# Four tiles per loop body, seven single-row fields in four tiles instead of six, and two offset buffers per queue

## The chip, the cores and the metric

The kernel runs on one core of one Trainium2 chip. The time is the device time of one execution in microseconds; runs are compared by their medians. GpSimd is POOL in the profile, the vector engine DVE, the matrix engine PE, the scalar engine ACT, the sync engine SP. "ACTq" and "SPq" are the instructions that those two engines' sequencers carry out themselves, here above all the starting of DMAs.

## The reference

A DeepFM recommender over 16384 samples with 39 fields of 26000 values each. Each field's value picks a row of 64 numbers (and one linear weight) from a table:

```python
idx = x + OFFSETS[None, :]
sv = jax.nn.sigmoid(sparse_var * 15.0); sv = jnp.where(sv > 0.001, sv, 0.0)
embed_x = emb_table[idx] * sv                       # [16384, 39, 64]
trans = jnp.einsum('bfi,foi->bfo', embed_x, Wt) + bt
sum_f = trans.sum(axis=1)
fm = 0.5 * jnp.sum(sum_f * sum_f - (trans * trans).sum(axis=1), axis=-1, keepdims=True)
lin = lin_table[idx].sum(axis=1) + lin_bias
h = embed_x.reshape(B, -1)                          # then three layers of width 400, each
h = jax.nn.relu((h @ W + b) * (BN_INV * g) + be)
y = jax.nn.sigmoid(lin + fm + h @ Wout + bout)
```

## The kernel before

The samples are cut into 128 tiles of 128, one sample per partition. For every tile and field one table row (65 floats: embedding and linear weight) has to come to each partition. The rows of two tiles fit in `rows` (two slots, tile t in slot t % 2). A tile's 39 fields form five chunks of eight (the last has seven).

Rows come in two ways. GpSimd gathers one field of a tile, 128 rows, with one indirect DMA (`gather`, L238), its row numbers taken from `index`. The two queues SP and ACT fetch the rest one row at a time, a plain DMA of 260 bytes whose address is in a register (`fetch_block`, L184): SP the rows of partitions 0 to 63, ACT those of 64 to 127. `HW_FIELDS` says which fields go this way: the last field (38) in slot 0, the last two (37 and 38) in slot 1. So GpSimd has 38 gathers in an even tile and 37 in an odd one, 75 in a pair, and each queue 192 rows in a pair. Both belong to chunk 4, the last.

The byte offsets of the single rows are worked out at the start for the whole run (L456, L458), stored to `hw_index` (L208) and loaded back pair by pair as a list into one buffer per queue, `stage[q]` (`load_stage`, L172). From there a register read (L179) takes 32 offsets, and 32 DMAs follow; this makes a block. The list of the next pair is loaded behind the last row of a pair, and waited for at the head of the next turn of the loop (L220 on SP, L556 on ACT).

PE waits for a chunk's rows, transposes them (L272), and multiplies them with the first layer's weights and the fields' transforms (L282, L284). DVE scales and copies the transposes (L363), sums up (L369, L375) and then works out the chunk's row numbers for two tiles later, which also says that the slot's chunk is free: it raises `gather_ready` by one (L386). GpSimd waits for that ahead of each chunk (L254, L255); the queues wait for it ahead of each tile, for chunk 4 (L217, L218 and L223). The hidden layers of the tile before are woven into a tile's chunks. After the last tile its hidden layers follow, the sigmoid of all logits on ACT (L564) and one store by SP (L228).

All loops turn once per pair of tiles: SP and ACT 63 times after a first pair written out, GpSimd 63 times after a first pair (L249), PE and DVE 63 times after tile 0, with tile 127 written out.

Of the kernel before, what the change touches and what calls it, by code (L numbers as in the profile page):

```python
# [29 lines left out]
REGS = 32  # L30
# [3 lines left out]
HW_FIELDS = ((F - 1,), (F - 2, F - 1))  # L34
HW_LIST = [(slot, f) for slot in range(2) for f in HW_FIELDS[slot]]
HW_N = len(HW_LIST) * HALF
# [4 lines left out]

C_ID, C_OFF, C_COEF, C_HW, C_END = 0, P, P + F, P + F + PARTS, P + F + PARTS + 2 * HW_N

# [5 lines left out]

def deepfm_kernel(nc, table, hw_table, rx, rx_hw, consts, gate, gate_row, w1, wt, bt, bt_col, w2, w3, gain, bias, beta,  # L50
# [3 lines left out]
    HW_PAIRS = rx_hw.shape[0]  # L54
    HW_BYTES = hw_table.shape[0] * ROW_BYTES
    assert TILES % 2 == 0 and TILES >= 6 and HW_PAIRS == TILES // 2 + 1

    ctx = ExitStack()
    with ctx:
# [14 lines left out]
        hw_raw = sb("hw_raw", [HW_PAIRS, 2 * HW_N], I32)  # L74
        hw_scaled = sb("hw_scaled", [HW_PAIRS, 2 * HW_N], I32)
        hw_offset = sb("hw_offset", [HW_PAIRS, 2 * HW_N], I32)
        stage = [sb(f"stage{q}", [1, HW_N], I32) for q in range(2)]
# [39 lines left out]
        hw_base = const_sb[0:HW_PAIRS, C_HW:C_HW + 2 * HW_N]  # L117
# [16 lines left out]
        stage_in = [sem(f"stage_in{q}") for q in range(2)]  # L134
        rows_in = [[sem(f"rows_in{s}_{c}") for c in range(CHUNKS)] for s in range(2)]
        hw_rows_in = [[sem(f"hw_rows_in{s}_{f}") for f in HW_FIELDS[s]] for s in range(2)]
        stored = sem("stored")

        first_index = sem("first_index")
# [30 lines left out]
        def load_stage(eng, q, pair):  # L170

            eng.dma_start(stage[q][0:1, :], hw_index[bass.ds(pair, 1), HW_N * q:HW_N * (q + 1)]).then_inc(stage_in[q], 16)  # L172

        def fetch_block(eng, name, q, slot, n, b):

            f = HW_FIELDS[slot][n]
            at = HW_LIST.index((slot, f)) * HALF + b * REGS
            regs = [eng.alloc_register(f"{name}_{slot}_{n}_{b}_{j}") for j in range(REGS)]
            eng.load(regs, stage[q][0:1, at:at + REGS])  # L179
            col = f % 2 * EW  # L180
            for j in range(REGS):
                p = q * HALF + b * REGS + j
                first = eng.snap(regs[j], donate=True, min_val=0, max_val=HW_BYTES - ROW_BYTES)
                eng.dma_start(rows[p:p + 1, slot, f // 2, col:col + EW].bitcast(U8),  # L184
                              hw_bytes[bass.ds(first, ROW_BYTES)].unsqueeze(0)).then_inc(hw_rows_in[slot][n], 16)

        def fetch_slot(eng, name, q, slot):

            for n in range(len(HW_FIELDS[slot])):
                for b in range(HALF // REGS):  # L190
                    fetch_block(eng, name, q, slot, n, b)
# [4 lines left out]
        def _(sp):  # L196
# [13 lines left out]
            load_stage(sp, SP_Q, 0)  # L210
            sp.wait_ge(stage_in[SP_Q], 16)
            for slot in range(2):
                fetch_slot(sp, "sp_first", SP_Q, slot)
            load_stage(sp, SP_Q, 1)
            with sp.Fori(0, PAIR_LOOPS) as i:

                sp.wait_ge(gather_ready, i * (2 * CHUNKS) + CHUNKS)  # L217
                sp.sem_inc(fetches_begun, 1)  # L218
                sp.wait_ge(stage_in[SP_Q], i * 16 + 32)
                sp.sem_inc(fetches_begun, 1)  # L220
                fetch_slot(sp, "sp", SP_Q, 0)
                sp.wait_ge(gather_ready, (i + 1) * (2 * CHUNKS))
                sp.sem_inc(fetches_begun, 1)  # L223
                fetch_slot(sp, "sp", SP_Q, 1)
                load_stage(sp, SP_Q, i + 2)
# [3 lines left out]
            sp.wait_ge(stage_in[SP_Q], 16 * HW_PAIRS)  # L229
            sp.wait_ge(stored, 16)  # L230

        @block.gpsimd
        def _(pool):
            def gather(slot, c):
                for f in fields_of(c):
                    if f in HW_FIELDS[slot]:
                        continue
                    pool.indirect_dma_start(  # L238
                        rows[:, slot, f // 2, f % 2 * EW:(f % 2 + 1) * EW], None, table,
                        bass.IndirectOffsetOnAxis(ap=index[:, slot, f:f + 1], axis=0),  # L240
                    ).then_inc(rows_in[slot][c], 16)


            pool.wait_ge(first_index, 1)
            for slot in range(2):
                for c in range(CHUNKS):
                    gather(slot, c)

            with pool.Fori(0, TILES // 2 - 1) as i:  # L249
                for slot in range(2):  # L250
                    for c in range(CHUNKS):


                        pool.wait_ge(gather_ready, i * (2 * CHUNKS) + slot * CHUNKS + c + 1)  # L254
                        pool.sem_inc(gathers_begun, 1)  # L255
                        gather(slot, c)

        @block.tensor
        def _(pe):
            def transpose_rows(t, uses, slot, c):  # L260


                n = len(fields_of(c))
                if c == CHUNKS - 1:
                    n -= len(HW_FIELDS[slot])
                    for landed in hw_rows_in[slot]:
# [380 lines left out]
```

## Time and profile before

| | us |
|---|---|
| median of three runs | 6040.2 (6038.98 to 6040.35) |
| the profiled execution, its own time | 6053.27 |
| its span, first to last instruction | 6051.5 |
| GpSimd busy | 4547.5 (75%) |
| PE busy (matmul) | 4496.3 (74%) |
| DVE busy | 1781.0 (29%) |

A page of the profile has the engines' busy time, the chain of work that ended last, the costliest groups of instructions and the DMAs. Issuing a DMA is not counted as busy time of ACT or SP; how long the two queues take is seen in the timeline, where one row merges a run of like instructions: start, length, engine, line, operation and how many.

### The profile page before, as it was taken

The numbers are of one execution on the slowest core, as the hardware profiler recorded it, in microseconds if no ns is written. First come the engines' busy times: TensorE is split into PE (matmuls) and PEld (weight loads), VectorE is DVE, ScalarE is ACT, GpSimd is POOL, SyncE is SP. The second block draws the span as 40 slices with busy tenths as digits, with TensorE's granted clock in tenths as the row PEclk, the third lists the DMA queues.
The fourth block names the chain that finished last, engine by engine and source line by source line (L and its number), as shares of the span: only waits on it lengthen the run. The fifth ranks groups of instructions, "written<-read, shape, count | busy, mean of one in ns | idle before, by whom it ended". The sixth has DMA issues, their size and how long they took to land.

```text
span 6051.5 us, 100061 instructions
## 1 busy us (share of the span) xinstructions
PE 4496.3 (74%) x15952; PEld 2721.8 (45%) x15952; DVE 1781.0 (29%) x5145; ACT 4.1 (0%) x4; POOL 4547.5 (75%) x4804
## 2 busy tenths in 40 slices
PE   5777777777777777777777777777777777777777
PEld 3444444444444444444444444444444444444444
DVE  2332223232222222322322223222222222222222
ACT  0000000000000000000000000000000000000000
POOL 7777777777777777777777777777777777777775
PEclk8989888888888888888888888888888888888888
DMA  4222222212222222222222222222222222222221
GB/s 126 29 29 29 29 28 29 29 29 29 29 29 29 28 29 28 29 29 28 29 29 28 29 29 29 29 29 29 28 29 29 29 29 29 29 29 28 29 29 23
DMA packets 209283, 187.05 MB, mean 31 GB/s; under 512 B 126944, under 2 KB 130820, under 8 KB 208132
## 3 DMA queue, kind: packets, MB, share of 16 engines
q0 software_dynamic: 153600, 160.05, 16.7%
q10 hardware_dynamic: 26678, 9.53, 2.5%
q1 hardware_dynamic: 28366, 12.20, 2.4%
q14 instruction: 635, 5.20, 0.3%
q8 instruction: 4, 0.07, 0.0%
HBM read 181.21 MB, written 0.17 MB: 30 GB/s over the span
## 4 chain that ended last, share of the span: by engine, by line
POOL 70%; issue 24%; DMA 2%; PE 2%; ACTq 1%; DVE 1%; POOLq 1%; SPq 1%; DVEq 0%; ACT 0%
POOL rows L238 70%; DMA rows<-table,index 2%; ACTq L184 1%; PE x_ps L272 1%; PE h_ps L282 1%; DVE xT L363 0%; PE y_ps L299 0%; SPq L203 0%; DVE q_ps L369 0%; DMA hw_index<-hw_offset 0%; POOLq L254 0%; ACTq L179 0%; POOLq L255 0%; PE q_ps L284 0%; DMA rows<-hw_table 0%
## 5 line engine op out<-in xcount | busy, mean ns | idle before, releaser
L238 POOL DMA_INDIRECT rows<-table,index x4800 | 4547.3, 947 | 1471.1 <-issue 1456.1
L282 PE MATMUL h_ps<-w_sb,xT 128*128 128x465 f32 x5120 | 2824.2, 637 | 161.0 <-DVE xT L363 158.2
L284 PEld LDWEIGHTS q_ps<-wt_sb,xT 128*128 128x128 f32 x5120 | 1081.4, 211 | 1225.0 <-issue 1225.0
L363 DVE TENSOR_TENSOR xT<-x_ps,gate_sb 128x512 f32<-128x512 f32 x640 | 442.8, 692 | 3703.7 <-PE x_ps L272 3663.2
L272 PE MATMUL x_ps<-const_sb,rows 128*128 128x128 f32 x2560 | 488.7, 322 | 1357.7 <-DMA rows<-table,index 1288.5
L282 PEld LDWEIGHTS h_ps<-w_sb,xT 128*128 128x128 f32 x5120 | 913.8, 219 | 352.3 <-issue 165.0
L284 PE MATMUL q_ps<-wt_sb,xT 128*128 128x128 f32 x5120 | 1058.5, 291 | 0.0
L272 PEld LDWEIGHTS x_ps<-const_sb,rows 128*128 128x128 f32 x2560 | 325.1, 160 | 1446.3 <-DMA rows<-table,index 1376.0
L299 PE MATMUL y_ps<-w_sb,hT 100*128 100x400 f32 x2048 | 815.4, 546 | 1.6 <-DVE hT L414 1.6
L299 PEld LDWEIGHTS y_ps<-w_sb,hT 100*128 100x128 f32 x2048 | 408.1, 210 | 266.5 <-issue 73.3
L369 DVE SCALAR_TENSOR_TENSOR q_ps<-q_ps,rows 128x512 f32<-128x512 f32 x640 | 441.4, 690 | 1.6 <-PE q_ps L284 1.6
L397 DVE TENSOR_TENSOR y_ps<-y_ps,scale_sb 128x400 f32<-128x400 f32 x256 | 149.2, 583 | 324.5 <-PE y_ps L299 324.5
L292 PE MATMUL zT_ps<-const_sb,z 128*100 128x128 f32 x1024 | 219.9, 356 | 3.7 <-DVE z L399 3.7
L414 DVE TENSOR_SCALAR hT<-zT_ps 100x512 f32<-100x512 f32 x256 | 176.8, 690 | 1.7 <-PE zT_ps L292 1.7
L292 PEld LDWEIGHTS zT_ps<-const_sb,z 128*100 128x100 f32 x1024 | 169.1, 172 | 7.4 <-DVE z L399 5.1
L386 DVE TENSOR_TENSOR index<-rx_sb,const_sb 128x8 int32<-128x8 f32 (+2 forms) x640 | 108.9, 170 | 147.8 <-DVE parts L375 146.8
L375 DVE TENSOR_REDUCE parts<-rows 128x1 f32<-128x8 f32 x640 | 100.8, 157 | 0.0
L369 DVE DVE_READ_ACCUMULATOR q_ps<-q_ps,rows 128x1 f32 x640 | 90.4, 141 | 0.0
L399 DVE TENSOR_TENSOR z<-h_ps,shift_sb 128x465 f32<-128x465 f32 x128 | 82.3, 643 | 4.4
L397 DVE TENSOR_TENSOR h_ps<-h_ps,scale_sb 128x465 f32<-128x465 f32 x128 | 82.2, 642 | 0.0
L399 DVE TENSOR_TENSOR y_ps<-y_ps,shift_sb 128x400 f32<-128x400 f32 x128 | 74.6, 583 | 4.5
L421 DVE SCALAR_TENSOR_TENSOR y_ps<-y_ps,wout_sb 128x400 f32<-128x400 f32 x128 | 74.5, 582 | 4.4
(46 smaller groups left out, 259.0 us busy)
## 6 DMA issues: line engine op xcount, KB each, us to landing
rows<-hw_table SPq DMA_DIRECT2D x12288, 0.3 KB
rows<-hw_table ACTq DMA_DIRECT2D x12288, 0.3 KB
rows<-table,index POOLq DMA_INDIRECT x4800, 3.4
w_sb<-w SPq DMA_DIRECT2D x5, 928.0 KB, 27.3
rx_sb<-rx SPq DMA_DIRECT2D x1, 2457.0 KB, 25.9
gated_wt<-gate_row ACTq DMA_DIRECT2D x1, 1280.0 KB, 7.3
bt_sb<-bt ACTq DMA_DIRECT2D x1, 1280.0 KB, 11.9
wt_sb<-wt SPq DMA_DIRECT2D x1, 1280.0 KB, 14.3
```

What stands on the lines that cost most here:

```text
L238: pool.indirect_dma_start(rows[:, slot, f // 2, f % 2 * EW:(f % 2 + 1) * EW], None, table, bass.IndirectOffsetOnAxis(ap=index[:, slot, f:f ...
L272: last = nc.tensor.transpose(bank[:, j, :], rows[:, slot, k, 1:1 + 2 * E], identity)
L282: nc.tensor.matmul(h_ps[slot][:, 0:H2], xT[:, buf, j, :], w1_sb[:, k, :], start=(k == 0), stop=(k == PAIRS - 1))
L284: last = nc.tensor.matmul(q_ps[buf][:, j, :], xT[:, buf, j, :], wt_sb[:, k, :], start=True, stop=True)
L292: last = nc.tensor.transpose(zT_ps[0:KH, j, :], z[:, KH * j:KH * (j + 1)], identity)
L299: last = nc.tensor.matmul(y_ps[:, 0:H], hT[:, j, :], w23_sb[:, layer, j, :], start=(j == 0), stop=(j == HK - 1))
L363: nc.vector.tensor_tensor(xT[:, buf, :, :], x_ps[buf][:, :, :], g, ALU.mult).then_inc(xT_ready, 1)
L369: nc.vector.scalar_tensor_tensor(q_ps[buf][:, :, :], q_ps[buf][:, :, :], 1.0, rows[:, slot, CP * c:CP * (c + 1), 1:1 + 2 * E], ALU.mult, A ...
L386: nc.vector.tensor_tensor(index[:, slot, fs[0]:fs[-1] + 1], rx_sb[:, bass.ds(src, len(fs))], offsets[:, fs[0]:fs[-1] + 1], ALU.add).then_i ...
L397: nc.vector.tensor_tensor(ps, ps, scale_sb[:, layer, 0:width], ALU.mult).then_inc(z_scaled, 1)
L399: nc.vector.tensor_tensor(to, ps, shift_sb[:, layer, 0:width], ALU.add).then_inc(z_ready, 1)
L414: nc.vector.tensor_scalar(hT[:, :, :], zT_ps[0:KH, :, :], 0.0, None, ALU.max).then_inc(hT_ready, 1)
```

## The change

- `HW_FIELDS` gets one entry for each of four tiles: field 38 in the first, fields 37 and 38 in the three others. So seven tile-fields in four tiles come as single rows, not six, and GpSimd has 149 gathers in four tiles, not 150.
- The loops of the queues and of GpSimd turn once per four tiles (32 times), with no first part written out; PE's turns 31 times, with its last three tiles written out. DVE keeps its loop of two tiles.
- Each queue has two list buffers, one for each half of a body (two tiles). A half's list for the next body is loaded when the half's rows have been started, that is, half a body ahead of its use.
- The semaphores for landed rows of chunk 4 are now one per tile of the body; the two fields of a tile share one.
- The list is padded to 256 offsets per half: `hw_index` has 33 rows of 1024 numbers instead of 65 of 384, and the constants grow by 640 columns.

```diff
-HW_FIELDS = ((F - 1,), (F - 2, F - 1))
+HW_FIELDS = ((F - 1,), (F - 2, F - 1), (F - 2, F - 1), (F - 2, F - 1))
+BODY = len(HW_FIELDS)
+STAGES = 2
+PER_STAGE = BODY // STAGES
-C_ID, C_OFF, C_COEF, C_HW, C_END = 0, P, P + F, P + F + PARTS, P + F + PARTS + 2 * HW_N
+C_ID, C_OFF, C_COEF, C_HW, C_END = 0, P, P + F, P + F + PARTS, P + F + PARTS + HW_N
...
+        def fetch_bodies(eng, name, q):
+
+            for s in range(STAGES):
+                load_stage(eng, q, 0, s)
+            with eng.Fori(0, BODIES) as i:
+                for s in range(STAGES):
+
+                    eng.wait_ge(stage_in[q][s], i * 16 + 16)
+                    eng.sem_inc(fetches_begun, 1)
+                    for u in range(PER_STAGE * s, PER_STAGE * (s + 1)):
+
+                        eng.wait_ge(gather_ready, i * (BODY * CHUNKS) + (u + 1) * CHUNKS)
+                        eng.sem_inc(fetches_begun, 1)
+                        fetch_tile(eng, name, q, u)
+                    load_stage(eng, q, i + 1, s)
...
-            with pool.Fori(0, TILES // 2 - 1) as i:
-                for slot in range(2):
+            with pool.Fori(0, BODIES) as i:
+                for u in range(BODY):
                     for c in range(CHUNKS):
-                        pool.wait_ge(gather_ready, i * (2 * CHUNKS) + slot * CHUNKS + c + 1)
+                        pool.wait_ge(gather_ready, i * (BODY * CHUNKS) + (u * CHUNKS + c + 1))
                         pool.sem_inc(gathers_begun, 1)
-                        gather(slot, c)
+                        gather(u, c)
...
-            with pe.Fori(0, PAIR_LOOPS) as i:
-                tile(i * 2 + 1, 1, i + 1)
-                tile(i * 2 + 2, 0, i + 2)
-            tile(TILES - 1, 1, TILES // 2)
+            with pe.Fori(0, BODIES - 1) as i:
+                for u in range(1, BODY):
+                    tile(i, u)
+                tile(i + 1, 0)
+            for u in range(1, BODY):
+                tile(BODIES - 1, u)
```

## Rows read from the trace of the kernel before

**Rows 1.** The page, parts 1 (engines) and 4 (chain that ended last):

```profile
PE 4496.3 (74%) x15952; PEld 2721.8 (45%) x15952; DVE 1781.0 (29%) x5145; ACT 4.1 (0%) x4; POOL 4547.5 (75%) x4804
...
POOL 70%; issue 24%; DMA 2%; PE 2%; ACTq 1%; DVE 1%; POOLq 1%; SPq 1%; DVEq 0%; ACT 0%
```

**Rows 2.** The page, part 5: count | busy us, mean ns | idle before, its releaser:

```profile
L238 POOL DMA_INDIRECT rows<-table,index x4800 | 4547.3, 947 | 1471.1 <-issue 1456.1
```

**Rows 3.** Waits, whole run: us in total, times, longest:

```profile
POOL rows L238 <- issue: 1456.1, 4763, 0.3
...
PE x_ps L272 <- DMA rows<-hw_table: 68.4, 5, 24.0
...
POOL rows L238 <- DVE index L386: 11.0, 36, 0.3
```

**Rows 4.** Busy time by stretch, 3000 to 3094 us (engine, busy us, count):

```profile
3000.00:3094.00 94.00, 69.05 (x248) 42.37 (x247) 27.51 (x80) 0.00 (x0) 71.02 (x76) 0.87 0.21 29
```

**Rows 5.** GpSimd's timeline (start, us) across one turn of its loop:

```profile
3092.68 0.94 POOL L238 DMA_INDIRECT rows<-table,index  x1 [0.30 <-issue]
3093.93 0.94 POOL L238 DMA_INDIRECT rows<-table,index  x1 [0.30 <-issue]
```

**Rows 6.** ACT's timeline in the middle of the run:

```profile
2808.74 84.62 ACTq L184 DMA_DIRECT2D rows<-hw_table  x192
2893.53 0.22 ACTq L172 DMA_DIRECT2D stage<-hw_index  x1
2903.11 84.18 ACTq L184 DMA_DIRECT2D rows<-hw_table  x192
2987.47 0.22 ACTq L172 DMA_DIRECT2D stage<-hw_index  x1
2996.70 83.66 ACTq L184 DMA_DIRECT2D rows<-hw_table  x192
3080.53 0.22 ACTq L172 DMA_DIRECT2D stage<-hw_index  x1
3090.21 9.94 ACTq L184 DMA_DIRECT2D rows<-hw_table  x29
```

**Rows 7.** Waits of the SP queue, whole run:

```profile
SPq L223 <- DVE index L386: 541.8, 58, 10.2
SPq L220 <- DMA stage<-hw_index: 290.0, 63, 7.4
```

**Rows 8.** ACT's timeline at the start:

```profile
55.96 76.73 ACTq L184 DMA_DIRECT2D rows<-hw_table  x192
...
228.20 75.47 ACTq L184 DMA_DIRECT2D rows<-hw_table  x192
303.85 0.22 ACTq L172 DMA_DIRECT2D stage<-hw_index  x1
313.36 75.22 ACTq L184 DMA_DIRECT2D rows<-hw_table  x192
...
398.30 75.45 ACTq L184 DMA_DIRECT2D rows<-hw_table  x192
```

**Rows 9.** SP's timeline, 200 to 400 us:

```profile
225.03 73.71 SPq L184 DMA_DIRECT2D rows<-hw_table  x192
298.94 0.23 SPq L172 DMA_DIRECT2D stage<-hw_index  x1
309.74 73.56 SPq L184 DMA_DIRECT2D rows<-hw_table  x192
```

**Rows 10.** The register reads of line L179: ns min/median/max, first and last start:

```profile
L179 SPq TENSOR_LOAD <-stage x384: 2026/2122/2282, 53.5 to 5977.6; - x192
L179 ACTq TENSOR_LOAD <-stage x384: 2119/2243/2393, 53.7 to 5978.0; - x192
```

**Rows 11.** Waits of the SP queue, 200 to 560 us (all that it lists):

```profile
SPq L220 <- DMA stage<-hw_index: 21.5, 4, 5.6
```

**Rows 12.** GpSimd's timeline, its first gather:

```profile
4.47 1.08 POOL L238 DMA_INDIRECT rows<-table,index  x1 [4.01 <-DVE index L453]
```

**Rows 13.** DMA issues: KB each, median us from issue to landing:

```profile
rx_sb<-rx SPq DMA_DIRECT2D x1, 2457.0 KB, 25.9
...
const_sb<-consts ACTq DMA_DIRECT2D x1, 281.5 KB, 3.1
```

**Rows 14.** SP's timeline in the setup:

```profile
25.66 6.71 SPq L204 DMA_DIRECT2D rx_sb<-rx  x1
```

**Rows 15.** PE's timeline at the last chunk's transposes:

```profile
6021.21 0.60 PE L272 MATMUL x_ps<-const_sb,rows 128*128 128x128 f32 x4
```

**Rows 16.** Line L238, landing of the gathers:

```profile
DMA to landing us min/median/max: 2.3/3.4/9.0
```

**Rows 17.** DMA queues, 3000 to 3094 us: packets, MB, share of 16 engines:

```profile
q14 instruction: 10, 0.08, 0.3%
```

More of the change, by code:

```diff
@@ L168, in deepfm_kernel @@
         probs_ready = sem("probs_ready")
[L170 to L191, printed above, removed]
+        def load_stage(eng, q, body, s):
+            at = (STAGES * q + s) * STAGE_ROWS
+            eng.dma_start(stage[q][s][0:1, :], hw_index[bass.ds(body, 1), at:at + STAGE_ROWS]).then_inc(stage_in[q][s], 16)
+        def fetch_tile(eng, name, q, u):
+            fs = HW_FIELDS[u]
+            n = HALF * len(fs)
+            blocks = -(-n // REGS)
+            for b in range(blocks):
+                js = range(n * b // blocks, n * (b + 1) // blocks)
+                at = stage_at(u) + js[0]
+                regs = [eng.alloc_register(f"{name}_{u}_{j}") for j in js]
+                eng.load(regs, stage[q][u // PER_STAGE][0:1, at:at + len(js)])
+                for j, reg in zip(js, regs):
+                    f, p = fs[j // HALF], q * HALF + j % HALF
+                    col = f % 2 * EW
+                    first = eng.snap(reg, donate=True, min_val=0, max_val=HW_BYTES - ROW_BYTES)
+                    eng.dma_start(rows[p:p + 1, u % 2, f // 2, col:col + EW].bitcast(U8),
+                                  hw_bytes[bass.ds(first, ROW_BYTES)].unsqueeze(0)).then_inc(hw_rows_in[u], 16)
@@ new lines, in fetch_bodies @@
+        def fetch_bodies(eng, name, q):
[10 more added lines that the diff above has]
+                    load_stage(eng, q, i + 1, s)
+            for s in range(STAGES):
+                eng.wait_ge(stage_in[q][s], 16 * (BODIES + 1))
@@ L233, in _, with gather @@
         def _(pool):
-            def gather(slot, c):
+            def gather(u, c):
+                slot = u % 2
+                landed = last_rows_in[u] if c == CHUNKS - 1 else rows_in[slot][c]
                 for f in fields_of(c):
-                    if f in HW_FIELDS[slot]:
+                    if f in HW_FIELDS[u]:
                         continue
@@ L453, in _ @@
             nc.vector.tensor_tensor(index[:, :, :], rx_sb[:, 0:2 * F].rearrange("p (s f) -> p s f", s=2),
-                                    offsets.unsqueeze(1).to_broadcast([P, 2, F]), ALU.add).then_inc(first_index, 1)
+                                    offsets.unsqueeze(1).to_broadcast([P, 2, F]), ALU.add).then_inc(gather_ready, 2 * CHUNKS)
             dve.wait_ge(hw_raw_in, 16)
@@ L592 @@
     consts[:, C_COEF + MLP] = 1.0
-    hw_first = np.repeat([(f - HW_FIRST) * (V // F) * ROW_BYTES for _, f in HW_LIST], HALF)
-    consts[:, C_HW:] = np.tile(hw_first, 2)
+    hw_first = np.zeros((2, STAGES, STAGE_ROWS), np.float32)
+    for u, fs in enumerate(HW_FIELDS):
+        for n, f in enumerate(fs):
+            at = stage_at(u) + HALF * n
+            hw_first[:, u // PER_STAGE, at:at + HALF] = (f - HW_FIRST) * (V // F) * ROW_BYTES
+    consts[:, C_HW:] = hw_first.reshape(-1)
     gate = np.zeros((FP, E), np.float32)
@@ L611 @@
     bt[:F * E] = asnp(L0_rec_bt).reshape(-1)
-    tiles = asnp(r_x).reshape(2, HALF, B // P, F)
-    rx_hw = np.zeros((B // P // 2 + 1, 2, len(HW_LIST), HALF), np.int32)
-    for n, (slot, f) in enumerate(HW_LIST):
-        rx_hw[:-1, :, n, :] = tiles[:, :, slot::2, f].transpose(2, 0, 1)
+    bodies = B // P // BODY
+    tiles = asnp(r_x).reshape(2, HALF, bodies, BODY, F)
+    rx_hw = np.zeros((bodies + 1, 2, STAGES, STAGE_ROWS), np.int32)
+    for u, fs in enumerate(HW_FIELDS):
+        for n, f in enumerate(fs):
+            at = stage_at(u) + HALF * n
+            rx_hw[:-1, :, u // PER_STAGE, at:at + HALF] = tiles[:, :, :, u, f].transpose(2, 0, 1)
     arrays = {
@@ L621 @@
         "rx": asnp(r_x).reshape(P, (B // P) * F),
-        "rx_hw": rx_hw.reshape(B // P // 2 + 1, 2 * HW_N),
+        "rx_hw": rx_hw.reshape(bodies + 1, HW_N),
         "consts": consts,
```

99 lines of the change are left out of this document (34 added, 65 removed).

## The prediction

> **What bounds the kernel now.** I read the page first. GpSimd's row gathers hold 75% of the span and are the one line on the chain that ended last: 70%, with 24% "issue" beside them [rows 1]. That is what an engine looks like that is never free: 4800 gathers of 947 ns with 1471.1 us of idle between them [rows 2], and nearly all of that idle is 4763 gaps of at most 0.3 us with no releaser, 1456.1 us together; the waits for an index, which is the wait for a free buffer, come to 11.0 us in 36 pieces of at most 0.3 us [rows 3]. So GpSimd never waits for anybody. One gather costs (4547.3 + 1471.1) / 4800 = 1.254 us. In the middle of the run it is a little less: 76 gathers begin in 94 us, and on either side of a turn of its loop they stand 1.25 us apart [rows 4, 5]. Six early ones are slow; I take 1.252 us for those that the change removes.
>
> Next, the two queues that fetch single rows. A pair of tiles is 192 rows on each. In the middle of the run the ACT queue needs 84.62, 84.18 and 83.66 us for them, then a list of offsets is loaded, and the next pair begins 9.2 to 9.7 us after that [rows 6]. The SP queue shows what stands in this time: a wait for a freed buffer in the middle of a pair, 541.8 us in 58, 9.3 us each, and a wait for the list, 290.0 us in 63, 4.6 us each [rows 7]. The first is the queues' slack against GpSimd; the second is a wait on a transfer just issued. Neither delays anybody now: PE waits for these rows only at the start, 68.4 us in five [rows 3].
>
> **How much the queues can carry** is read from the start of the run, where they are behind and don't wait for a buffer. There the ACT queue's 192 rows take 75.47, 75.22 and 75.45 us [rows 8], the SP queue's 73.71 and 73.56 [rows 9]. One of the six list reads into registers (L179, 2.243 us on ACT, 2.122 on SP [rows 10]) comes ahead of the first row, so a block of 32 rows with its read is (75.4 + 2.24) / 6 = 12.95 us on ACT, and (73.6 + 2.12) / 6 = 12.62 on SP.
>
> **The change, part by part.**
>
> *Gathers.* Field 37 of every second even tile moves from GpSimd to the queues: 149 gathers in four tiles, not 150. That is 32 less: 32 x 1.252 = 40.1 us, all on the path. If nothing else is late, the span is 6051.5 - 40.1 = 6011.4 us.
>
> *Rows.* Each queue gets 7 x 64 = 448 rows in four tiles instead of 384: 14 blocks, on ACT 14 x 12.95 = 181.3 us.
>
> *List in two buffers.* The list is loaded half a body, some 90 us, ahead of its use, and the wait for it (4.6 us, at the start 21.5 / 4 = 5.4 us on SP [rows 7, 11]) should be gone. Behind that wait are queued the rows of two tiles, and PE waits for these; its cover is the half body, and if that were gone it would be 4 to 5 us twice per body, 290 us in all. What the gap between bodies keeps is the loop's turn: on SP 309.74 - 299.17 = 10.57 us, less the wait of 5.4 and the read of 2.12, leaves 3.1 us [rows 9, 10, 11]. It is paid 32 times, not 63. The list load itself stands 0.40 us behind the last row (228.20 + 75.47 = 303.67 to 304.07 [rows 8]), twice per body; the waits for tiles in between have one each in the measured 192 rows, I add 0.1.
>
> *An ACT body* is then 181.3 + 3.1 + 0.8 + 0.1 = 185.3 us, an SP body 14 x 12.62 + 4.0 = 180.7. **GpSimd's body** is 149 x 1.252 = 186.5 us. So the slack goes from 9.3 us a pair to 1.2 us in four tiles. No row shows the queues under full load for a whole run; the bounds are the SP queue's 180.7 and, above, the first pair's rate on ACT during the setup's big transfers (76.73 us [rows 8]): (76.73 + 2.24) / 6 x 14 + 4.0 = 188.3. I take 185.4, by the rows nearest to it, since the early pairs run both queues at once with the rows hardly interrupted.
>
> *The start* now counts. GpSimd begins at 4.47 us [rows 12]; the ACT queue's first row is at 55.96 [rows 8], behind the weights and the stored offsets. Before, the queues gained some 9 us a pair; up to 560 us the SP queue waited for its list alone, so it had not yet caught up [rows 11], and later it waits for buffers [rows 7]. Now they gain 1.1 us a body, 35 us in 32 bodies, and begin some 50 behind. So **the ACT queue ends last**, by a little. Two list loads instead of one put its first row 0.3 us later; the constants grow from 563 to 1203 columns, 281.5 to 601.5 KB, which landed 3.1 us after issue [rows 13], so at most 3.5 us more, and I take 1 us, on GpSimd's start too. The offsets' arithmetic in the setup (DVE, 1024 columns on 33 partitions instead of 384 on 65) and its store have the queues' other setup transfers over them: SP stores the offsets behind the row indices, whose issue began at 25.66 us [rows 14] and which landed 25.9 us later [rows 13]; price nothing, under 2 us without that cover.
>
> *What GpSimd and PE make of the lag.* GpSimd needs a buffer again two tiles (93 us) after its last gather of the old tile. Rows 50 us late and some 12 us of PE and DVE behind them leave about 30 us: no stall. PE's loop body gets twice as long and turns half as often; PE is idle a quarter of the time [rows 1], price nothing.
>
> *The end.* From the transposes of the last chunk (6021.21) to the end of the span 30.3 us [rows 15]; this stays, and hangs on the last single row.
>
> **The sum** against the profiled execution (span 6051.5, time 6053.3): the first row 57.2, its read 2.3 us earlier, 54.9; 32 bodies of 185.4, 5932.8; the first body 2.9 us slower (76.73 against 75.47 for 192 rows, x 448 / 192); less the 3.5 us of the loop's turn and list load after the last row: 5987.1. Landing 2.3 us, the shortest landing of a gather [rows 16], since none stands for these rows: 5989.4. Tail 30.3: 6019.7, and 1.8 around the span: **6021.5 us**. GpSimd's own end by the same count is 6011.4 + 1.0 + 1.8 = 6014.2. The median of the runs is 6040.2 / 6053.3 = 0.9978 of the profiled time: 6008 and 6001. I forecast **6008 us**, 0.5% faster.
>
> One rule of the Trainium skill goes against the step that carries this. "DMA: Bandwidth & Descriptors", section "Issuing engines are not separate DMA queues", has it that the time a sequencer takes to start a DMA is usually small beside the DMA. Here it is not: 192 rows hold their queue 75 us. By the rule the rows would cost nothing and GpSimd's 6001 would be the sum.
>
> **The rivals.**
>
> *GpSimd still ends last.* If the body on ACT is under 185.2 us (6014.2 instead of 6021.5 is 7.3 / 32 = 0.23 us a body), the time is **6001**. For it: the profiled run may slow queues that issue a traced instruction every 0.3 us more than it slows GpSimd. Against: the mid-run blocks are no faster than the early ones.
>
> *The gain is eaten by the queue.* Between 186.0 and 186.8 us a body (0.6 to 1.4 more than I take, 19 to 45 us) the time is within 0.2% of now, about **6040**.
>
> *The queue falls behind, slower.* Over 186.8 us a body the queue alone needs more than now; at the upper bound of 188.3 it is 6008 + 2.9 x 32 = **6101**. It would come from both queues holding all their slices busy, out of step, where now they pause together 9 us a pair. For it: the body of the first pair. Against: the early pairs.
>
> *GpSimd's loop outgrows its instruction memory, slower.* The queues' turn of 3.1 us goes with 10 instruction transfers per pair [rows 17]; GpSimd's turn costs nothing [rows 5]. Its body grows from 75 gathers and 10 waits to 149 and 20. If its turn then costs the queues' 3.1 us, 32 x 3.1 = 99 us come on the path: 6001 + 99 = **6100**; it decides from 40 / 32 = 1.25 us a turn. "Runtime: NRT & Kernel Launch", section "Instruction fetch mechanics", says that a taken branch stalls when its target is outside the two pages held, and gives most engines 32 KiB. Some 190 instructions of 64 bytes are 12 KB, an estimate from that page and its section on the NEFF; by it the loop still fits.
>
> **How the numbers follow.** The ACT queue ends last within 6001 to 6028: 0.40. GpSimd still ends last: 0.26. Eaten: 0.15. Queue slower: 0.11. GpSimd's turn: 0.08. Faster by over 0.2% (what a measurement of this kernel can tell from no change) is 0.66, the same 0.15, slower 0.19. Range 5997 to 6055: GpSimd's case with a few us for its removed gathers at 1.254 and the start, up to 1.5 us a body over mine.
>
> **What would show it.** 4768 gathers; the list's wait gone from the SP queue's waits; ACT's body, from one body's first row to the next, 185 to 186 us, with no wait inside; PE waiting for single rows in most tiles, not in five; a last gather near 5979 and a last single row near 5987. A GpSimd gap at each loop turn, or a wait for an index, would make it wrong; so would ACT bodies over 186.8 us.

## The result, and the profile after

The changed kernel takes 6118.8 us (median; 6117.9 to 6121.0), the kernel before, run beside it, 6039.6 us: a ratio of 1.0132, 95% interval 1.0116 to 1.0148. It is 1.3% slower where I had forecast 0.5% faster, and 111 us over the forecast of 6008. Three further runs of it, below, gave 6120 to 6122.

The page of the changed kernel, parts 1 (engines), 3 (DMA queues: packets, MB, share of 16 engines; q0 is GpSimd's, q1 SP's, q10 ACT's), 4 (chain that ended last, by engine and by line) and 5 (the gathers):

```profile
PE 4027.4 (66%) x15952; PEld 2483.7 (41%) x15952; DVE 1780.9 (29%) x5145; ACT 4.1 (0%) x4; POOL 4505.1 (74%) x4772
...
q0 software_dynamic: 152576, 158.98, 16.9%
q10 hardware_dynamic: 30776, 10.42, 4.2%
q1 hardware_dynamic: 32396, 12.83, 4.2%
...
ACTq 81%; issue 17%; SPq 1%; DMA 0%; PE 0%; DVE 0%; ACT 0%; DVEq 0%
...
L249 POOL DMA_INDIRECT rows<-table,index x4768 | 4504.9, 945 | 1515.5 <-issue 1417.8
```

The gathers are the 4768 of the forecast. But the chain has changed hands: GpSimd's 70% [rows 1] is gone from it, and 81% is now ACT's queue, which issues single rows. That much was forecast too; its pace was not. Waits of the changed kernel, whole run (us in total, times, longest), PE and GpSimd first, then the SP queue:

```profile
PE x_ps L277 <- DMA rows<-hw_table: 1841.2, 97, 23.9
...
POOL rows L249 <- DVE index L394: 91.2, 125, 3.9
```

```profile
SPq L212 <- DVE index L394: 162.8, 30, 10.0
...
SPq L208 <- DMA stage<-hw_index: 0.7, 1, 0.7
```

PE waited 68.4 us for single rows [rows 3]; now it waits 1841.2, in 97 of the 128 tiles. GpSimd, which waited 11.0 us for an index, now waits 91.2: since PE is late, buffers come free late. The SP queue's wait for its list, 290.0 us in 63 [rows 7], is 0.7 us in one: the two list buffers do what they are there for. Its wait for a buffer fell from 541.8 to 162.8 us; SP still has slack, ACT has none.

ACT's timeline (start us, us, line, rows) shows how its pace changes. A body's first half is a run of 192 rows, its second half one of 256. The first bodies:

```profile
57.02 79.69 ACTq L197 DMA_DIRECT2D rows<-hw_table  x192
...
139.63 107.23 ACTq L197 DMA_DIRECT2D rows<-hw_table  x256
...
252.69 76.65 ACTq L197 DMA_DIRECT2D rows<-hw_table  x192
...
332.25 103.11 ACTq L197 DMA_DIRECT2D rows<-hw_table  x256
...
440.84 75.06 ACTq L197 DMA_DIRECT2D rows<-hw_table  x192
...
518.80 101.15 ACTq L197 DMA_DIRECT2D rows<-hw_table  x256
...
625.66 74.52 ACTq L197 DMA_DIRECT2D rows<-hw_table  x190
```

and the middle of the run:

```profile
3071.46 75.27 ACTq L197 DMA_DIRECT2D rows<-hw_table  x192
...
3149.64 103.68 ACTq L197 DMA_DIRECT2D rows<-hw_table  x256
...
3258.76 75.25 ACTq L197 DMA_DIRECT2D rows<-hw_table  x192
...
3336.90 105.28 ACTq L197 DMA_DIRECT2D rows<-hw_table  x256
...
3447.62 2.58 ACTq L197 DMA_DIRECT2D rows<-hw_table  x7
```

Body 3 lasts 440.84 to 625.66, 184.8 us, where 185.4 was forecast. In the middle bodies last 187.3 and 188.9, and no wait for a buffer stands in them: the second half has gone from 101 to 104 and 105 us. Over the run the 31 distances from body to body average 188.45 us. At the end the last row is issued at 6079.37 and lands 7.45 us later (the chain that ended last):

```profile
6079.37 7.45 DMA rows<-hw_table
```

### The profile page after: what moved, and what is told of

The parts are those of the page before. It is cut to its first block, busy times and chain, and to the rows that moved or that the text cites. A ratio compares the mean times of both kernels' runs of the same rounds, so it can differ in the third digit from the quotient of the medians.

```text
span 6116.9 us, 107895 instructions
## 1 busy us (share of the span) xinstructions
PE 4027.4 (66%) x15952; PEld 2483.7 (41%) x15952; DVE 1780.9 (29%) x5145; ACT 4.1 (0%) x4; POOL 4505.1 (74%) x4772
## 4 chain that ended last, share of the span: by engine, by line
ACTq 81%; issue 17%; SPq 1%; DMA 0%; PE 0%; DVE 0%; ACT 0%; DVEq 0%
ACTq L197 65%; ACTq L192 16%; SPq L228 0%; DMA hw_index<-hw_offset 0%; ACTq L181 0%; PE y_ps L304 0%; DMA rows<-hw_table 0%; SPq L229 0%; ACTq L211 0%; ACTq L204 0%; PE h_ps L287 0%; ACTq L212 0%; DMA stage<-hw_index 0%; DVE hT L422 0%; PE zT_ps L297 0%
## 5 line engine op out<-in xcount | busy, mean ns | idle before, releaser
L287 PE MATMUL h_ps<-w_sb,xT 128*128 128x465 f32 x5120 | 2463.0, 563 | 211.0 <-DVE xT L371 208.5
L277 PE MATMUL x_ps<-const_sb,rows 128*128 128x128 f32 x2560 | 434.4, 297 | 1841.2 <-DMA rows<-hw_table 1841.2
L289 PEld LDWEIGHTS q_ps<-wt_sb,xT 128*128 128x128 f32 x5120 | 972.8, 190 | 1025.8 <-issue 1025.8
L289 PE MATMUL q_ps<-wt_sb,xT 128*128 128x128 f32 x5120 | 983.7, 274 | 0.0
L287 PEld LDWEIGHTS h_ps<-w_sb,xT 128*128 128x128 f32 x5120 | 800.5, 192 | 388.8 <-issue 168.5
L304 PE MATMUL y_ps<-w_sb,hT 100*128 100x400 f32 x2048 | 924.1, 605 | 1.6 <-DVE hT L422 1.6
L304 PEld LDWEIGHTS y_ps<-w_sb,hT 100*128 100x128 f32 x2048 | 463.6, 238 | 321.3 <-issue 171.1
L297 PE MATMUL zT_ps<-const_sb,z 128*100 128x128 f32 x1024 | 153.7, 273 | 3.7 <-DVE z L407 3.7
L297 PEld LDWEIGHTS zT_ps<-const_sb,z 128*100 128x100 f32 x1024 | 116.5, 128 | 4.9 <-DVE z L407 4.9
```

Source lines behind the costliest of these rows:

```text
L277: last = nc.tensor.transpose(bank[:, j, :], rows[:, slot, k, 1:1 + 2 * E], identity)
L287: nc.tensor.matmul(h_ps[slot][:, 0:H2], xT[:, buf, j, :], w1_sb[:, k, :], start=(k == 0), stop=(k == PAIRS - 1))
L289: last = nc.tensor.matmul(q_ps[buf][:, j, :], xT[:, buf, j, :], wt_sb[:, k, :], start=True, stop=True)
L297: last = nc.tensor.transpose(zT_ps[0:KH, j, :], z[:, KH * j:KH * (j + 1)], identity)
L304: last = nc.tensor.matmul(y_ps[:, 0:H], hT[:, j, :], w23_sb[:, layer, j, :], start=(j == 0), stop=(j == HK - 1))
```

## The experiments

Two explanations were to be told apart from the start. **A**: all single rows of both queues go through one path, which GpSimd's packets use too; when more arrive than it serves, transfers wait, and at a certain depth the queues are held up in issuing. **B**: ACT's queue issues slower by itself, in a longer body or out of step with SP. All edits are against the changed kernel. "Body" is ACT's distance from one body's first row to the next body's; means over a run are worked out from all starts in the trace.

**e1, the structure without the added rows** (six fields in four tiles, as before):

```
-HW_FIELDS = ((F - 1,), (F - 2, F - 1), (F - 2, F - 1), (F - 2, F - 1))
+HW_FIELDS = ((F - 1,), (F - 2, F - 1), (F - 1,), (F - 2, F - 1))
```

> The changed kernel with six tile-fields as single rows in four tiles (fields 38; 37 and 38; 38; 37 and 38), as before the change: loops, lists and semaphores of the change alone. Theory A (all single rows of both queues pass one path that serves a row in about 0.21 us, 188.45 us / 896 rows, whichever queue issues it): 768 rows need 161.5 us of the 187.8 us that 150 gathers take, so GpSimd ends last, 6040 within 10 us, and no block of 32 rows on the ACT queue is over 13.2 us on average by its place in the body. Theory B (the queue issues more slowly late in a long body, by the body's length or by running out of step with the other queue): the time is 6040 too, since 12 blocks of 13.4 us fit, but the late blocks of a body take 13.3 to 13.7 us as in the changed kernel.

Measured 6042.2 us, ratio 1.0003 (0.9989 to 1.0017). The longer bodies and the two list buffers are worth nothing and cost nothing here, where GpSimd ends last; all of the 79 us comes with the 128 rows per four tiles that move to the queues. The blocks (from the start of a read to the end of its last row) settle nothing between A and B: from body 7 on, two places of the twelve average 13.4 us, over A's 13.2, and the other late ones 12.8 to 13.1, under B's 13.3.

**e2 and e7, half the step** (13 fields in eight tiles, so 16 gathers fewer than before, not 32). e7 also keeps the offset constants out of the tile that GpSimd's first index waits for:

```
-HW_FIELDS = ((F - 1,), (F - 2, F - 1), (F - 2, F - 1), (F - 2, F - 1))
+HW_FIELDS = ((F - 1,), (F - 2, F - 1), (F - 1,), (F - 2, F - 1), (F - 2, F - 1), (F - 2, F - 1), (F - 1,), (F - 2, F - 1))
-STAGES = 2
+STAGES = 4
...
-            act.dma_start(const_sb[:, :], consts).then_inc(const_in, 16)
+            act.dma_start(const_sb[:, :], consts[:, 0:C_HW]).then_inc(const_in, 16)
```

> Bodies of eight tiles with thirteen tile-fields as single rows (six and a half in four tiles), four list buffers per queue. Theory A: 1664 rows at 0.21 us are 350 us, 299 gathers of 1.252 us are 374.3 us, so GpSimd ends last and the time falls by the 16 gathers saved, 16 x 1.252 = 20 us, to 6020 (GpSimd never waiting for an index). Theory B: 26 blocks of 13.4 us and 6 us are 354 us, the same time. The rival that a loop of 299 gathers outgrows GpSimd's instruction memory: 3.1 us at each of 16 turns, 6070.

> The kernel with thirteen tile-fields as single rows in eight tiles, and the offsets' constants loaded by a DMA of their own on 17 partitions instead of as 2048 columns of the constants on 128. There GpSimd began at 8.25 us, in the kernel before at 4.47. Theory A: GpSimd still ends last, so the 3 to 4 us of its start come off: 6029 - 4 = 6025. If the queues' rows ended last in spite of 13 x 128 x 0.21 = 350 us against GpSimd's 374, the time would stay at 6029.

Measured 6029.1 us for e2, ratio 0.9980 (0.9966 to 0.9994), 9 us over its expectation, and 6023.2 us for e7, ratio 0.9974 (0.9963 to 0.9984). e7 beats both kernels. Sixteen gathers at 1.25 us are 20 us; 15.8 of them show in e7. GpSimd's first gather in e7, from its timeline, stands where it was before the change [rows 12]; in the changed kernel it is at 7.03, in e2 at 8.25:

```profile
4.37 1.08 POOL L251 DMA_INDIRECT rows<-table,index  x1 [3.91 <-DVE index L463]
```

So trading gathers for rows is right, up to a point between 13 and 14 fields in eight tiles.

**e10, one list buffer**:

```
-STAGES = 2
+STAGES = 1
```

> The changed kernel with one list buffer per queue again, for all four tiles of a body, loaded behind its last row and waited for at the head of the next. Theory A: the list's DMA stands behind the rows that have backed up, so the wait is over 10 us, and the shared path is idle only from the list's landing to the first row (the register read of 2.2 us and some 2 us of landing): 190 to 194 us a body, 6170 to 6300. Without anything backed up, the wait would be the 4.6 us of the kernel before, and a body 188.45 + 4.6 = 193 us, 6265: the wait itself tells the two apart.

Measured 6202.1 us, ratio 1.0271 (1.0252 to 1.0289). The SP queue's waits and a body of ACT:

```profile
SPq L208 <- DMA stage<-hw_index: 298.4, 32, 10.8
```

```profile
3121.50 178.07 ACTq L197 DMA_DIRECT2D rows<-hw_table  x448
3299.74 0.22 ACTq L181 DMA_DIRECT2D stage<-hw_index  x1
3313.02 16.97 ACTq L197 DMA_DIRECT2D rows<-hw_table  x43
```

The wait is 9.3 us per body for a list of 448, a little under A's bound of 10 and twice the 4.6 us of the other case; a body is 191.3 us. The two buffers are worth 83 us. The row to look at is the first of ACT: 448 rows, with as many rows on SP and all the gathers, in 178.07 us. In the changed kernel the same 448, with 0.7 us for a list load in their midst, take 3253.32 - 3071.46 = 181.9 us here and up to 185.1 in other bodies from body 7 on. The means are 178.9 us over e10's bodies and 183.0 over these. With a pause of 13 us at each body's end, the rows between two pauses are issued faster.

**e5, half the bytes** (128 of each row's 260):

```
-                                  hw_bytes[bass.ds(first, ROW_BYTES)].unsqueeze(0)).then_inc(hw_rows_in[u], 16)
+                                  hw_bytes[bass.ds(first, 128)].unsqueeze(0)).then_inc(hw_rows_in[u], 16)
```

> The changed kernel, in which each single row brings 128 bytes instead of 260 (the rest of the row holds zeros); as many DMAs as in the changed kernel. Theory A with a price per transfer: 188.45 us a body, 6119. Theory A with a price per byte: the path needs about half, nothing backs up, ACT's body 185.4 us, 6021. Theory B: 6119.

Two executions, 6118.6 and 6177.8 us; the bodies of the first average 188.4, and why the second, which was not traced, is 59 us longer is open. Half the bytes gain nothing: the price goes by the transfer and not by the byte.

**e9, each row as two pieces of 130 bytes**, meant to double the transfers. 

> The changed kernel, in which each single row is moved as two pieces of 130 bytes by the same DMA. Theory A with a price per piece on one DMA engine that takes all single rows: three pieces a row with the semaphore's instead of two, 188.45 x 3 / 2 = 283 us a body, 9140. Theory A with the two pieces on two engines, each of which then has a piece and a semaphore write per row: no engine has less to do, 188.45 us a body, 6119. A price that is shared out over the engines: body 184 us, 5970 to 6000.

6122.2 us, but the trace has the packets of the changed kernel, 14336 of 260 bytes on ACT's queue: the pieces went as one. It says nothing of its question and serves as one more run of the change.

**e3, 65 rows on SP and 63 on ACT**, to shift work to the queue with slack. 

> The changed kernel with the single rows of each field divided 65 to SP and 63 to ACT instead of 64 and 64: 441 rows on ACT and 455 on SP in four tiles, the same 896 together. Theory A (one shared path): nothing changes, ACT's body stays within 1 us of 188.45 and the time within 30 us of 6119. Theory B (the ACT queue's own issue is what is slow): ACT's body falls with its rows, 188.45 x 441 / 448 = 185.5 us, SP's stays under that, and the time is 6119 - 32 x 2.95 = 6025.

7582.3 us. A side effect covers the question. The reads of offsets into registers (ns min/median/max), first in the changed kernel, then in e3:

```profile
L192 SPq TENSOR_LOAD <-stage x448: 2023/2123/2306, 54.6 to 6060.8; - x150
L192 ACTq TENSOR_LOAD <-stage x448: 2137/2237/2411, 54.8 to 6066.9; - x150
```

```profile
L194 SPq TENSOR_LOAD <-stage x576: 1602/5436/5622, 54.5 to 7512.5; - x192
L194 ACTq TENSOR_LOAD <-stage x448: 2249/6898/7320, 54.7 to 7539.5; - x150
```

By place in the list, a read that starts at a multiple of four offsets (every read of the changed kernel does) takes 2.0 to 2.4 us for 26 offsets on SP and 2.2 to 2.6 for 31 or 32 on ACT; from all other starts reads of these lengths take 5.4 to 5.6 and 6.8 to 7.3 us. The split stays untested.

**e6, fewer rows on SP** (field 37 left out of SP's half; ACT's queue is untouched):

```
                     f, p = fs[j // HALF], q * HALF + j % HALF
+                    if q == SP_Q and f != F - 1:
+                        continue
```

> The changed kernel, in which SP leaves out its rows of field 37 (256 instead of 448 rows in four tiles; those places hold zeros); ACT's queue has exactly the instructions of the changed kernel. Theory A: 704 rows need 148 us of the shared path, nothing backs up, and ACT's body falls to the 185.4 us forecast: 6119 - 32 x 3.05 = 6021. Theory B in the form that ACT's long body is slow by itself: ACT's body stays at 188.45 and the time at 6119.

6001.2 us, ratio 0.9935 (0.9917 to 0.9954): ACT, with nothing changed in its own work, issues a body in 184.3 us, and GpSimd's gathers end last again. B, as an explanation by ACT's queue alone, is out.

**e4, fewer gathers** (2 of 8 in each chunk, 40 in a body; both queues' rows complete):

```
-                for f in fields_of(c):
-                    if f in HW_FIELDS[u]:
-                        continue
+                for f in fields_of(c)[:2]:
```

> The changed kernel, in which GpSimd gathers only the first two fields of each chunk (40 gathers in four tiles instead of 149; the other places hold zeros or old rows); both queues fetch all their 896 rows. Theory A with GpSimd's packets on the same path: the path has its share of GpSimd's transfers (16.9% of the engines' time) back, so a row takes 0.21 x 0.83 = 0.175 us, 157 us a body, nothing backs up and ACT's body is 185.4 us or less: 6021. Theory A without GpSimd's packets mattering, and theory B: 188.45 us a body, 6119.

5966.7 us (5964.3 and 5969.1), bodies of 183.9 us. GpSimd's traffic counts too, as A wants, and for more than in A's expectation of 6021 us.

Now A itself. For every row of ACT's queue the trace gives the time from its issue to the start of its packet. Medians by body, with the body's length beside them, in four executions of the changed kernel (worked out from the trace's records):

```
body                   1     2     3     4     5     6     7     8
result run, wait us   0.9   1.0   4.8   6.2   9.4  11.1  12.5  12.1
            body us  195.7 188.2 184.8 185.1 185.1 185.8 190.7 188.7
e15,        wait us   2.4   8.3  11.8  12.6  12.6  12.3  12.6  12.4
            body us  186.2 183.9 186.0 189.3 190.2 188.4 189.9 187.8
e11,        wait us   2.6   8.3  12.3  12.4  12.6  12.7  12.5  12.6
            body us  186.5 183.8 187.6 188.8 188.1 188.8 189.1 188.4
e9,         wait us   1.8   7.7  11.5  12.6  12.6  12.6  12.3  12.5
            body us  187.6 183.7 185.7 189.2 189.3 189.4 187.7 189.6
```

In all four the wait grows from body to body, stops at about 12.5 us, and bodies go from some 185 to 188.5 us on the mean when it gets there. One body doesn't fit: the second of the result run, beyond the setup's transfers, took 188.2 us with a wait of 1.0 (e5's second, 191.1 with 0.9). In e10 the same wait grows from 1 to some 8 to 10 us within a body and is gone after the pause. The rate agrees: in the changed kernel 188.45 us / 896 rows = 0.210 us a row; in e10 180.3 us of issue and some 8 of growth, 0.210.

**e11, e15: the change unaltered again.** 

> The changed kernel, unaltered, as the run that the next one stands beside on the same chip: 6119 within 10 us, ACT's body 188.45 us, by either theory.

> The changed kernel, unaltered, beside three kernels of the same chip in which SyncE's queue fetches fewer single rows (896 rows a body here). Every theory expects 6119 us, an ACT body of 188.3 to 188.5 us once the transfers in flight have reached 12 us, and each of the other three is read against this one.

6120.3 us and 6120.9 us, ratio 1.0137 (1.0120 to 1.0154) for e15.

**e12, one tile's field 37 off SP** (832 rows in a body in place of 896), A's sharpest test:

```
                     f, p = fs[j // HALF], q * HALF + j % HALF
+                    if q == SP_Q and f != F - 1 and u == BODY - 1:
+                        continue
```

> The changed kernel, in which SP leaves out its 64 rows of field 37 in the last tile of a body alone (those places hold zeros or old rows): 384 rows on SP, 448 on ACT, and ACT's queue has exactly the instructions of the changed kernel. Theory A: 832 rows at 0.2103 us are 175 us, under the 184 us that ACT's queue needs when nothing backs up (measured with SP's rows of field 37 all left out), so ACT's body is 184 to 185 us and the time 6001 to 6010. Theory B (ACT's long body is slow by itself): 188.45 us, 6119. A path that slows down in proportion to its load, without a limit: 1/4 of what leaving out four times as many rows gave (6119 - 6001), 6119 - 30 = 6090.

6112.0 us (6086.1 to 6126.8), the traced one 6086.1 with bodies of 187.5 us. A in its hard form fails: the rows' wait was at 1 us in every body from the third on, and ACT was slow all the same.

**e13, e16, e14: 704, 768 and 832 rows, on e15's chip.** SP's field 37 left out in all four tiles, in the third and fourth, and in the fourth.

> The kernel of e6 once more, on the chip of e15: SyncE's queue leaves out its half of field 37 in all four tiles of a body (192 rows fewer: 704 in place of 896), ScalarE's queue still issues its 448. A, one path that serves a single row in 0.21 us and costs nothing below that: 704 rows need 148 us, ACT's body 184 us, 6001 us. Chip theory (e6 was quicker because its chip's transfers were quicker, not because of its fewer rows): 186 to 187.5 us a body here, 6050 to 6095 us. Proportional theory (each row of SyncE's queue costs ACT's queue the same small time, 4.3 us a body for 192 rows): 184 us, 6001 us, as A.

> SyncE's queue leaves out its half of field 37 in the third and fourth tile of a body: 768 rows. A: 161 us of service in a body, 184 us a body, 6001 us. Proportional theory: 2/3 of the excess stands away, about 185.5 us a body, 6040 us. Chip theory: between e13 and e15 whatever that is.

> The kernel of e12 once more: SyncE's queue leaves out its half of field 37 in the fourth tile alone: 832 rows. A: 175 us of service in a body, 184 to 185 us a body, 6001 to 6010 us, and then e12's 187.5 us was its chip. Proportional theory: 187 us a body, 6090 us, as e12 had. If e13 comes at 184 us and this one at 187 or more on the same chip, the cost begins before the path is full, and the hard limit of A alone doesn't explain it.

e13: 6001.5 us in the traced execution and 6057.7 to 6063.8 us in six others (ratio 1.0036, 1.0023 to 1.0048). e16: 6023.9 traced, 6086.7 to 6100.1 in four others. e14: 6116.5 (6110.7 to 6119.0). So A's limit fails here too, the chip theory is not enough (one chip gives both numbers for one kernel), and no strict proportion to SP's rows holds either. ACT in e14:

```profile
1179.80 76.39 ACTq L201 DMA_DIRECT2D rows<-hw_table  x192
...
1259.09 101.42 ACTq L201 DMA_DIRECT2D rows<-hw_table  x256
...
1366.09 77.16 ACTq L201 DMA_DIRECT2D rows<-hw_table  x192
```

This body is 186.3 us; the mean is 188.4, as in the changed kernel, with a row's wait from issue to packet at 1 to 2 us on the mean in every part of it. The two DMA queues in 3000 to 3750 us (packets, MB, share of 16 engines), first the changed kernel, then e14:

```profile
q10 hardware_dynamic: 3589, 0.48, 4.2%
q1 hardware_dynamic: 3573, 0.48, 4.0%
```

```profile
q10 hardware_dynamic: 3554, 0.48, 1.1%
q1 hardware_dynamic: 3062, 0.41, 1.0%
```

The packets' time falls to a quarter, since none stand and wait, while ACT's issue doesn't speed up.

**e17, e18, e19: take away SP's rows, GpSimd's gathers (40 in place of 149), and both.**

```
             fs = HW_FIELDS[u]
+            if q == SP_Q:
+                return
```

> SyncE's queue fetches no rows at all (its half of the partitions keeps zeros); ScalarE's queue issues its 448 rows a body beside GpSimd's full 149 gathers. With SyncE's rows at full the body on ScalarE's queue is 188.4 us and the time 6119 to 6122. If ScalarE's issue is held up by the rows of the other queue alone: body 182.5 to 184 us, GpSimd ends last, 6001 us. If GpSimd's gathers hold it up by themselves, as the run with 704 rows hints (6001 us in one execution and 6058 to 6064 in six on one chip, with no transfers backed up in the one that was traced): body 185.5 to 186.5 us, 6035 to 6065 us. If neither other queue matters (ScalarE's queue is slow by itself): 188 us, 6119.

> The kernel of e4 once more: both queues fetch all their rows, GpSimd gathers 2 of 8 fields in each chunk (40 gathers a body in place of 149). If a body needs GpSimd's gathers beside the other queue to be slow: 183.9 us and 5964 to 5969 us, as e4. If it varies with the execution as the run with 704 rows does: up to 186 us, 6030 us.

> Both taken away: SyncE's queue fetches no rows and GpSimd gathers 40 times a body, so ScalarE's queue issues almost alone. This is the floor of a body there. If the queues hold one another up, by each other's rows and by gathers: 181 to 183 us a body, 5880 to 5940 us. If e18's 183.9 us is the floor already: 183.9 us, 5964 us.

Measured 6011.5 (5998.5 to 6012.3), 5968.7 (5962.6 to 6003.8) and 5868.2 us (5860.1 to 5967.1). One body of ACT in each; first e17, gathers without SP's rows:

```profile
1143.56 73.60 ACTq L199 DMA_DIRECT2D rows<-hw_table  x192
...
1220.04 98.71 ACTq L199 DMA_DIRECT2D rows<-hw_table  x256
...
1324.18 73.49 ACTq L199 DMA_DIRECT2D rows<-hw_table  x192
```

e18, SP's rows with few gathers:

```profile
1167.47 75.09 ACTq L197 DMA_DIRECT2D rows<-hw_table  x192
...
1245.46 101.46 ACTq L197 DMA_DIRECT2D rows<-hw_table  x256
...
1352.36 75.28 ACTq L197 DMA_DIRECT2D rows<-hw_table  x192
```

e19, neither:

```profile
1142.42 73.49 ACTq L199 DMA_DIRECT2D rows<-hw_table  x192
...
1218.80 98.79 ACTq L199 DMA_DIRECT2D rows<-hw_table  x256
...
1323.04 73.58 ACTq L199 DMA_DIRECT2D rows<-hw_table  x192
```

This is the clearest answer of the study. From first row to first row, ACT alone needs 180.6 us in the body shown. With all the gathers beside it, 180.6 too (later in that run it has caught up with GpSimd and waits for buffers, and GpSimd ends last). With SP's rows beside it, 184.9 in e18 and 183.9 on the mean in e4. With both, in the changed kernel, 188.4 on the mean. Together, with the runs above (ACT's body is the mean of a trace, or of two):

```
SP rows  gathers   ACT's body            time us
   0       40      180.8                 5860 to 5868 (one of 4: 5967)
   0      149      180.6, then waits     5998 to 6012
 448       40      183.9, 185.0          5963 to 5970 (one of 6: 6004)
 256      149      184.3, 184.3          6001 (3 of 9), 6058 to 6064 (6)
 320      149      185.6                 6024 (1 of 5), 6087 to 6100 (4)
 384      149      187.5, 188.4          6086 to 6127
 448      149      188.4, 188.5          6118 to 6123
```

SP's rows cost ACT 3.1 to 4.2 us a body; GpSimd's gathers cost nothing alone, and another 3.4 to 4.5 us when both queues run. The bodies alone, 180.6 and 180.8 us, are under every body that their expectations gave. Leaving out SP's rows leaves out its transfers, its issuing and its register reads together, and these runs don't part them.

Read the two columns with care where the times of a kernel differ. For 256 rows in e13, for 320, and for 384 in e12 the traced execution was the quickest of its kernel, and e18's, with 185.0, the longest of four. An estimate for the others: between e16's and e14's traced executions, in both of which ACT ends last, 2.8 us more a body are 92.0 us of time, 33 us for 1 us; by that 6058 to 6064 us are some 186.7 us a body at 256 rows, and 6087 to 6100 some 187.5 to 187.9 at 320. So most executions lose more to SP's rows than the column of bodies says.

**What stays open** is where the three meet. Transfers backed up to 12.5 us go with it in the changed kernel, but aren't needed: e14 shows the same body without them. In the changed kernel the two halves of a body take 75.4 and 104.7 us on the mean of bodies 9 to 31, in e14 77.2 and 103.0: the first loses its time late in the body, where the wait is longest, the second earlier. The second body of the result run, 76.65 and 103.11 us, is like e14's. In e14 the rows that ACT issues 0.5 to 0.9 us after a gather's start stand 0.34 to 0.35 us from the next and the others 0.33 to 0.34; in the changed kernel that part of the gather shows nothing, and rows issued 1.0 to 1.2 us after a start stand 0.01 us or more further apart. So there may be two ways of losing the same time, one by waiting transfers and one on the issuing side, and no run parts them. Nor is it known what makes one execution of e13 60 us longer than another; its longer ones were not traced.

## Why the prediction was wrong, point by point

**The body on ACT**, the step "I take 185.4", is the term that failed: 188.45 measured. The sum put the last row at 5987.1; it is at 6079.37, 92.3 us later. 31 distances, 3.05 us over each, are 94.6, less the 2.9 that I had added for the first body: 91.7 of these. The step rested on the early pairs [rows 8, 9], "since the early pairs run both queues at once with the rows hardly interrupted". They do, and bodies 3 to 6 of the changed kernel, 184.8 to 185.8 us, bear the price out; but it is not the price of a whole run.

What the runs show in its place: what ACT's 448 rows cost depends on what runs beside them, 180.8 us alone, 183.9 to 185.0 beside SP's rows, 188.4 beside SP's rows and the gathers. So the early pairs held 4.6 of the 7.6 us that the others cost; 3.0 were missing.

A pair before is 192 rows and then a pause of 9.6 us, in which the transfers that wait are worked off. I took that pause for slack of the queues against GpSimd [rows 6, 7]; by e10, whose rows are issued faster with a pause, it was more than that. The trace of before had the sign: within a pair the time from issue to packet grows there from 0.9 to some 5 us and is back at 0.9 after the pause. 384 rows of both queues in 76 us, and 4.4 us of growth, are 0.209 us a row, by which 896 rows need 187.6 us; counted from the 65th row on, where the growth begins, packets of the two queues start 0.215 to 0.219 us apart (pairs 2 to 6), and it would be 192 to 196. Either is beyond the 186.8 us that were to show me wrong. I had costed the issue and not asked how fast what is issued gets through. That the backlog is the cause, and not a sign that goes with it, isn't shown: e12 and e14 lose time without one.

**The rival** "the queue falls behind" is what happened, at a chance of 0.11. Its upper bound, 188.3 from the first pair [rows 8], was hit to 0.15 us. That is luck as to the figure: the first pair ran beside the setup's transfers, which are over by the middle of the run, and the changed kernel's first bodies, also beside them, took 186.2 to 195.7 us in four executions. Its guess at the mechanism ("both queues holding all their slices busy ... where now they pause together") is near what e10 shows; e14 shows that it isn't all. "Against: the early pairs" was one argument used twice, for the forecast and against its rival; a bound that a row shows under load deserved a better answer. The range ended at 6055 though this rival stood at 6101.

**From the profiled execution to the median**: I scaled by 0.9978, 13.5 us. That the profiled execution of before was longer than the others is GpSimd's doing, 947 ns for a gather [rows 2] against 945 in e1, whose traced execution is its median to 0.1 us. From start to start that is 1.252 us against 1.249, 14 us over 4800 gathers. But a gather's time is no part of a path on which ACT's queue ends last: the result's profiled run, 6118.95, is within 0.2 us of its median. The factor belonged to GpSimd's case alone. 92.3, 13.5 and 5.1 for the landing (7.45 us, where I had 2.3 from the gathers [rows 16]) make the 110.8 us to 0.1.

**The rule of the Trainium skill** that I set against my step is "DMA: Bandwidth & Descriptors", section "Issuing engines are not separate DMA queues": issue time is usually small. Here ACT's queue, with its register reads, is 81% of the chain. The section's other sentence, that DMAs of all these engines run on the same 16 and interleave, I passed over. The same page of the Trainium skill, section "Why a DMA increments its semaphore by 16 and not by 1", adds how many of the 16 a DMA uses: one where it moves a single element, on the SP and ACT queues the lowest-numbered. The trace agrees as far as it goes: 14336 rows of ACT are 14336 packets of 260 bytes and about as many of 4, while a gather is 16 packets of 2080 and 16 of 4; which engine a packet ran on isn't recorded. By that rule all rows of both queues would share one engine with a sixteenth of the gathers, which would be A's path.

**The list in two buffers** was right: its wait went from 290.0 us to 0.7, at no cost (e1). **Gathers** were right, 4768. **GpSimd's loop**, the other slower rival, did not come about: the distance across its turn is 1.24 to 1.26 us in all 31 turns, and e2, whose loop body is twice as long again, has 1.24 to 1.26 in its 15 turns too. **The start**: GpSimd's first gather moved by 2.6 us, where I took 1 of at most 3.5; it is not on the path. **"No stall" of GpSimd** was right while ACT kept the forecast pace; from 1950 us on one gather in each body starts 1.6 to 4.9 us behind the one before it, in place of 1.25. **PE waiting for single rows in most tiles** and **ACT bodies over 186.8 us would make it wrong** were the right things to look for.

## What to carry to other kernels

A pause in a queue is not free capacity until it is known what drains in it: before filling it, look at how long transfers take from issue to start at both ends of a busy stretch, and cost what is behind the queues as well as the queues. An issuer that costs another nothing alone can cost it time when a third one runs, as the gathers do here, so a price read from a stretch with pauses needs an upper bound from a loaded one, and that bound a real chance. And where the last gain is a few gathers, take half of it first: 13 fields in eight tiles gained 0.26% (e7) where 14 lost 1.3%.

## What the runs showed of the hardware

- Single rows of 260 bytes from two queues get through at 0.21 us each once they are backed up (the changed kernel and e10), and in the changed kernel the wait from issue to packet then stands at 12 to 13 us. With half the bytes (e5) a body is as long, and the wait stands at 13 to 14 us.
- ACT's 448 rows take 180.8 us a body alone, 183.9 to 185.0 beside SP's 448, 180.6 beside 149 gathers, and 188.4 beside both (e19, e4 and e18, e17, the changed kernel).
- Reading 32 offsets from a list into ACT's registers takes 2.1 to 2.4 us from a start at a multiple of 16 bytes in the list (the changed kernel) and 7.1 to 7.3 us from others (e3).
- A gather's price differs by execution: where all gathers run, 945 ns busy and 1.249 us from start to start in most, 947 to 948 ns and 1.251 or 1.252 us in four (before, e7, e9, e17), 946 and 1.250 in e11; each traced execution keeps its own throughout. e17 is a traced run at the higher one, with 6011.5 us where another of its executions, not traced, took 5998.5:

```profile
L251 POOL DMA_INDIRECT rows<-table,index x4768 | 4517.6, 947 | 1460.4 <-issue 1453.0
```
